# Half stage loads in two parts, and head sums by two wide instructions, in a graph network kernel

**Profile.** One profiled execution on the slowest core, in us unless ns is written; L12 is line 12 of the kernel. 1 busy time (PEld: TensorE's weight loads), 2 busy tenths in 40 slices (PEclk: granted clock), 3 DMA queues, 4 the chain that ended last, 5 costly groups with the idle time before them and its releaser, 6 DMA issues. The chain is left out here.

```text
span 6130.0 us, 163442 instructions
## 1 busy us (share of the span) xinstructions
PE 4679.0 (76%) x32887; PEld 3096.0 (51%) x32888; DVE 4665.2 (76%) x27594; ACT 3981.5 (65%) x10577; POOL 3854.2 (63%) x5381
## 2 busy tenths in 40 slices
PE   1377777777777777388888888888658888885799
PEld 0144444444444444255555555555335565554799
DVE  6588887787888787399999999999867777767233
ACT  3366666666666666388888888888767777776000
POOL 2277777777777777566666666666457777775000
PEclk8598888888889888699999999999879999997899
DMA  8767666666666666543333344334247777774898
GB/s 217 249 226 235 229 228 219 232 221 221 206 214 211 215 207 213 176 100 101 100 101 101 99 101 101 100 100 101 72 139 217 216 224 221 214 221 130 320 362 338
DMA packets 913880, 1148.58 MB, mean 187 GB/s; under 512 B 268468, under 2 KB 775459, under 8 KB 894916
## 3 DMA queue, kind: packets, MB, share of 16 engines
q1 hardware_dynamic: 785592, 743.62, 42.4%
q0 software_dynamic: 88560, 319.28, 13.9%
q10 hardware_dynamic: 39580, 84.01, 3.6%
HBM read 716.98 MB, written 429.60 MB: 187 GB/s over the span
## 5 line engine op out<-in xcount | busy, mean ns | idle before, releaser
L912 POOL DMA_INDIRECT rows<-rowS,idx x1616 | 1739.6, 1077 | 518.3 <-issue 511.2
L1632 POOL TENSOR_SCALAR one<-io128b,bufh 128x128 bf16<-128x128 bf16 x912 | 745.5, 817 | 697.8 <-DMA bufh<-rows 696.3
L2397 PE MATMUL psm<-msg,onem 128*128 128x260 f32 x3648 | 915.6, 395 | 202.2 <-issue 164.5
L1172 PE MATMUL psa<-one_c,one_s 128*128 128x392 bf16 x2352 | 577.3, 358 | 555.5 <-ACT cnts L1058 521.0
L2318 POOL TENSOR_TENSOR msg<-oj,heads 128x512 f32<-128x512 f32 x760 | 800.6, 1076 | 202.7 <-DMA oj<-rows 171.2
L1671 DVE CUSTOM_DVE_ANT_1 junk<-bufh,attb 128x128 bf16<-128x128 f32 x3648 | 924.5, 289 | 0.0
L2397 PEld LDWEIGHTS psm<-msg,onem 128*128 128x128 f32 x3648 | 649.5, 190 | 467.9 <-issue 391.3
L1666 DVE CUSTOM_DVE_ANT_0 junk<-bufh,attb 128x64 bf16<-128x64 f32 x3648 | 727.6, 235 | 106.8 <-ACT bufh L1714 104.6
L986 DVE TENSOR_TENSOR one_c<-ioc,pairS 128x1176 bf16<-128x1176 f16 x784 | 600.3, 766 | 265.0 <-DMA pairS<-pairs 164.6
L1754 PE MATMUL pre<-P3h,oneT 128*128 x5472 | 758.2, 275 | 0.0
L1710 ACT ACTIVATE lg<-pre 128x512 f32<-128x512 f32 x912 | 545.2, 598 | 220.9 <-PE pre L1754 208.5
(11 more groups left out here) (306 smaller groups left out, 9181.4 us busy)
## 6 DMA issues: line engine op xcount, KB each, us to landing
oj<-rows SPq DMA_DIRECT2D x912, 256.0 KB
bufh<-rows SPq DMA_DIRECT2D x912, 196.0 KB, 2.8
adj<-adj SPq DMA_DIRECT2D x70, 1568.0 KB, 9.5
adj<-cnts ACTq DMA_DIRECT2D x49, 1568.0 KB
eaS<-in_edge_attr_dram SPq DMA_DIRECT2D x201, 256.0 KB
low<-dlow SPq DMA_DIRECT2D x202, 252.0 KB
adj_early<-adj SPq DMA_DIRECT2D x28, 1568.0 KB, 8.8
rows<-blanktail POOLq DMA_DIRECT2D x20, 1620.0 KB, 43.1
```

Source lines behind the costliest of these rows:

```text
L912: eng.indirect_dma_start(out=m["rows"][h], out_offset=bass.IndirectOffsetOnAxis(ap=idx[s][:, k:k + 1], axis=0), in_=rows[s][:, k, :], in_o ...
L1172: mm = eng.matmul(psa[r][:, 0:z.GC], one_s[r][:, k, :], one_c[r][:, k, :], start=(k == 0), stop=(k == GT - 1))
L1632: eng.tensor_scalar(one[j % PRE][:, 1, :], m["io128b"][:, :], buf[j][:, 1, 0, LANE:LANE + 1], 0.0, ALU.add, ALU.is_equal).then_inc(second_ ...
L2397: mm = eng.matmul(psm[j][:, 0:C + H], one[q][:, k, :], msg[q][:, k, :], start=(k == 0), stop=(k == UT - 1))
```

**Starting point.**

| | before |
|---|---|
| median of 3 runs | 6138.52 us |
| lowest to highest | 6136.78 to 6140.14 us |
| profiled execution, own time | 6131.71 us |
| profiled execution, span | 6130.0 us |
| TensorE, share busy | 76% |
| VectorE, share busy | 76% |
| ScalarE, share busy | 65% |
| GpSimd, share busy | 63% |
| DMA, mean over the span | 187 GB/s |
| `rows` scatter, L912 on GpSimd | 1616 instructions, 1739.6 us busy, 518.3 us idle before them |
| `bufh` load, L1620 | 912 issues of 196 KB, 2.8 us from issue to landing |

**Task.**

```python
def _L0_gnn_ref(x, edge_attr, W, att, bias, bn_gamma, bn_beta, edge_index):
    act = jax.nn.softplus
    i, j = (edge_index[0], edge_index[1])          # i = src, j = dst
    x_i = x[i]
    x_j = x[j]
    out_i = act(jnp.concatenate([x_i, edge_attr], -1) @ W).reshape(-1, HEADS, DIM)
    out_j = act(jnp.concatenate([x_j, edge_attr], -1) @ W).reshape(-1, HEADS, DIM)
    alpha = act((jnp.concatenate([out_i, out_j], -1) * att).sum(-1))
    ...  # alpha normalised over all edges (mean, variance, gamma, beta), act again
    alpha = segment_softmax(alpha, i, N_NODES)
    msg = out_j * alpha[:, :, None]
    aggr = jax.ops.segment_sum(msg, i, num_segments=N_NODES)
    return aggr.mean(1) + bias

x = _layernorm(x + _L0_gnn_ref(x, edge_attr_64, ..., edge_index), axis=-1)
x = _layernorm(x + _L1_gnn_ref(x, edge_index, ...), axis=-1)   # two normalised graph convolutions and a relu
```

**Patch.** In the spread stage the sixteen multiply-and-reduce instructions of a step (64 elements each) become, for each half step, one multiply over 4 rows of 128 elements into an fp32 buffer and one reduction of that buffer; the one-hot work of the next step is placed between multiply and reduction. In the half stage the load of 196 floats a row is split: 128 floats of `out_j` still go to `buf`, the 68 floats behind them go to a new tile `side`, six buffers too. The `side` load is issued four units ahead and waits only until the copies and comparisons that read the buffer have been made; GpSimd and VectorE wait for `side` where they waited for the whole row, and the head sums wait for `out_in` as well.

```diff
@@ -40,6 +40,7 @@
 DOT = C + D + 2
 LANE = C + D + 1
 RW = DOT + DOTS
+AHEAD = 4
 NR_BUF = 4
 GQ = GB // NR_BUF
 CODE = 1024
@@ -747,7 +748,8 @@
         win = [sb(ctx, f"win{j}", [P, C], bf16) for j in range(2)]
         lg = [sb(ctx, f"lgS{h}", [P, 2, 2 * C], fp32) for h in range(2)]
         att_row = sb(ctx, "att_row", [P, H, D], fp32)
-        weighed = sb(ctx, "weighed", [P, K, DOTS, D], bf16)
+        weighed = [sb(ctx, f"weighed{h}", [P, K // 2, DOTS, D], fp32) for h in range(2)]
+        multiplied = sem(ctx, "multiplied")
         att_row_in = sem(ctx, "att_row_in")
         dotted = [sem(ctx, f"dotted{h}") for h in range(2)]
         pair = [sb(ctx, f"pairS{q}", [P, GT, 2, WIDE], fp16) for q in range(GQ)]
@@ -999,16 +1001,23 @@
                 columns(b, s, q)
                 lanes(b, s, q)
 
-            def dots(b, s, part):
+            def multiply(b, s, part):
 
                 t = step(b, s)
                 eng.wait_ge(out_ready[part], t + 1)
-                for k in range(part * K // 2, (part + 1) * K // 2):
-                    for n in range(DOTS):
-                        ins = eng.tensor_tensor_reduce(weighed[:, k, n, :], rows[s][:, k, n * D:(n + 1) * D],
-                                                       att_row[:, n, :], 1.0, 0.0, ALU.mult, ALU.add,
-                                                       rows[s][:, k, DOT + n:DOT + n + 1])
-                ins.then_inc(dotted[part], 1)
+                wait(eng, dotted[part], t)
+                n = K // 2
+                eng.tensor_tensor(weighed[part][:, :, :, :].rearrange("p k n d -> p k (n d)"),
+                                  rows[s][:, part * n:(part + 1) * n, 0:DOTS * D],
+                                  att_row[:, None, 0:DOTS, :].rearrange("p k n d -> p k (n d)")
+                                  .to_broadcast([P, n, DOTS * D]), ALU.mult).then_inc(multiplied, 1)
+
+            def add_up(b, s, part):
+
+                n = K // 2
+                eng.wait_ge(multiplied, 2 * step(b, s) + part + 1)
+                eng.tensor_reduce(rows[s][:, part * n:(part + 1) * n, DOT:DOT + DOTS], weighed[part][:, :, :, :], AX.X,
+                                  ALU.add).then_inc(dotted[part], 1)
 
             def body(b, s, h=1):
                 nxt = later(b, s, 1)
@@ -1025,10 +1034,14 @@
                     windows(*nxt)
                 if dense(b):
                     adj(b, s, 3)
-                dots(b, s, 0)
+                multiply(b, s, 0)
                 if dense(nxt[0]):
-                    adj(*nxt, 0)
-                dots(b, s, 1)
+                    columns(*nxt, 0)
+                add_up(b, s, 0)
+                multiply(b, s, 1)
+                if dense(nxt[0]):
+                    lanes(*nxt, 0)
+                add_up(b, s, 1)
 
             def blocks(b, h):
                 for s in range(NR_BUF):
@@ -1570,7 +1583,8 @@
     n_it = NU // BU
     with ExitStack() as ctx:
         P3 = sb(ctx, "P3h", [P, HB, PARTS, C], bf16)
-        buf = [sb(ctx, f"bufh{j}", [P, UT, 2, RW], fp32) for j in range(BU)]
+        buf = [sb(ctx, f"bufh{j}", [P, UT, 2, C], fp32) for j in range(BU)]
+        side = [sb(ctx, f"side{j}", [P, UT, RW - C], fp32) for j in range(BU)]
         one = [sb(ctx, f"one{q}", [P, UT, P], bf16) for q in range(PRE)]
         eaC = [sb(ctx, f"eaC{q}", [P, UT, D], fp32) for q in range(2)]
         eaT = [sb(ctx, f"eaTh{q}", [P, P], fp32) for q in range(2)]
@@ -1587,9 +1601,9 @@
         def sems(name, n=BU):
             return [sem(ctx, f"{name}{j}") for j in range(n)]
 
-        row_in, ea_kept, one_ready, second_ready, x_turned, o_turned, x_evac, o_evac, pre_ready, exp_done, sp_ready, \
+        side_in, out_in, ea_kept, one_ready, second_ready, x_turned, o_turned, x_evac, o_evac, pre_ready, exp_done, sp_ready, \
             sp_read = (sems(s) for s in (
-                "row_in", "ea_kept", "one_ready", "second_ready", "x_turned", "o_turned", "x_evac", "o_evac",
+                "side_in", "out_in", "ea_kept", "one_ready", "second_ready", "x_turned", "o_turned", "x_evac", "o_evac",
                 "pre_ready", "exp_done", "sp_ready", "sp_read"))
         att_in = sem(ctx, "att_in")
         parts_in = sem(ctx, "parts_in")
@@ -1614,10 +1628,23 @@
             for n in range(2):
                 eng.dma_start(attb[:, 1 - n, :, :], att[:, :, n * D:(n + 1) * D].to_broadcast([P, H, D]))\
                    .then_inc(att_in, 16)
+            def load_side(i, j, h):
+                wait(eng, ea_kept[j], i)
+                wait(eng, one_ready[j], i)
+                eng.dma_start(side[j][:, :, :], tiles(i, j, h)[:, :, C:RW]).then_inc(side_in[j], 16)
+
+            def load_out(i, j, h):
+                wait(eng, sp_read[j], i)
+                eng.dma_start(buf[j][:, :, 0, DOTS * D:C], tiles(i, j, h)[:, :, DOTS * D:C]).then_inc(out_in[j], 16)
+
             def body(i, h):
                 for j in range(BU):
-                    wait(eng, sp_read[j], i)
-                    eng.dma_start(buf[j][:, :, 0, DOTS * D:RW], tiles(i, j, h)[:, :, DOTS * D:RW]).then_inc(row_in[j], 16)
+                    load_out(i, j, h)
+                    if not (last(i) and j + AHEAD >= BU):
+                        load_side(*seg(i, j + AHEAD, BU), h)
+
+            for j in range(AHEAD):
+                load_side(0, j, 0)
 
             paired_parts(eng, z.its, body)
 
@@ -1626,18 +1653,18 @@
             def body(i, h):
                 for j in range(BU):
                     o, c = before(i, j, PRE, BU)
-                    eng.wait_ge(row_in[j], (i + 1) * 16)
+                    eng.wait_ge(side_in[j], (i + 1) * 16)
                     wait(eng, o_turned[o], c)
                     eng.sem_inc(keeping, 1)
-                    eng.tensor_scalar(one[j % PRE][:, 1, :], m["io128b"][:, :], buf[j][:, 1, 0, LANE:LANE + 1], 0.0,
+                    eng.tensor_scalar(one[j % PRE][:, 1, :], m["io128b"][:, :], side[j][:, 1, LANE - C:LANE - C + 1], 0.0,
                                       ALU.add, ALU.is_equal).then_inc(second_ready[j], 1)
                     eng.tensor_copy(m["sums"][:, 0:1 + DOTS, span((i * BU + j) * UT, UT)],
-                                    buf[j][:, :, 0, LANE:DOT + DOTS].rearrange("p k n -> p n k"))\
+                                    side[j][:, :, LANE - C:RW - C].rearrange("p k n -> p n k"))\
                        .then_inc(begun_sums, 1)
                     o, c = before(i, j, 2, BU)
                     wait(eng, x_turned[o], c)
                     eng.sem_inc(keeping, 1)
-                    eng.tensor_copy(eaC[j % 2][:, :, :], buf[j][:, :, 0, C:C + D]).then_inc(ea_kept[j], 1)
+                    eng.tensor_copy(eaC[j % 2][:, :, :], side[j][:, :, 0:D]).then_inc(ea_kept[j], 1)
 
             paired_parts(eng, z.its, body)
 
@@ -1647,14 +1674,15 @@
 
                 q = j % PRE
                 o, c = before(i, j, PRE, BU)
-                eng.wait_ge(row_in[j], (i + 1) * 16)
+                eng.wait_ge(side_in[j], (i + 1) * 16)
                 wait(eng, o_turned[o], c)
-                eng.tensor_scalar(one[q][:, 0, :], m["io128b"][:, :], buf[j][:, 0, 0, LANE:LANE + 1], 0.0,
+                eng.tensor_scalar(one[q][:, 0, :], m["io128b"][:, :], side[j][:, 0, LANE - C:LANE - C + 1], 0.0,
                                   ALU.add, ALU.is_equal).then_inc(one_ready[j], 1)
 
             def finish(i, j):
                 q = j % 2
                 o, c = before(i, j, 2, BU)
+                eng.wait_ge(out_in[j], (i + 1) * 16)
                 eng.wait_ge(sp_ready[j], i + 1)
                 wait(eng, sp_read[o], c)
                 if j == 0:
```

**Forecast.** It took GpSimd's scatters to bound the spread stage (0 us change) and VectorE, with gaps, the half stage (90 us saved): 6138 - 90 = 6048 us, range 5985 to 6115 us.

**After the run.** The kernel now needs 0.66% more time.

The changed kernel takes 6174.91 us (median of 8 runs, 6165.37 to 6185.94) against 6136.27 us before (8 runs). The ratio is 1.0066 with a 95% interval of 1.0054 to 1.0077: it is 39 us slower. The profiled execution took 6165.47 us, its span is 6163.8 us.

The account below looks back on a forecast made before the run.

Parts of the forecast that it names:

- Where the spread stage is bound: Spread stage: GpSimd sets the pace, 288 scatters with 0.30 us gaps fill 400 us; VectorE has about 2.2 us free a step.
- The cost of the wide instructions on VectorE: Spread stage: four wide instructions at 0.7 us each, 2.8 us a step, about what the sixteen small ones occupy.
- I forecast 0 us here, give or take 30 us for contention: Spread stage: the change there costs or saves 0 us, with 30 us either way for contention with GpSimd.
- The rival it named: Spread stage: four wide instructions a step each stretch a scatter from 0.96 to 1.35 us; 315 us more; slower: chance 0.07.
- The later release of the scatters meets a queue that is already behind: Spread stage: releasing scatters later costs nothing, since GpSimd's queue is already behind; part of the 0 us.
- ends VectorE's waits behind a late chain, 101 us: Half stage: the early `side` load removes VectorE's waits behind TensorE and ScalarE, 96.4 us in 1750, scaled to 101 us.
- gives 11 us of that back: Half stage: some gaps come back because TensorE and ScalarE are busy too, leaving 90 us saved of 101 us.
- The floor of "VectorE's busy time": Half stage: its time can't fall below VectorE's busy time, 1.81 us a unit.
- its 170 us: Half stage: the saving over 912 units if the stage reached the floor of VectorE's busy time.
- Twice the number of loads: Half stage: splitting the load adds DMA work, but the DMA share is only 0.39.

**Why the prediction was wrong.**

It forecast 6048 us (5985 to 6115) and a gain of 90 us, all of it in the half stage; the kernel took 6175 us and became 39 us slower. The main cause is contention in the spread stage: VectorE's new wide multiply keeps GpSimd's scatter instructions waiting, and they set that stage's pace. With the spread stage's change alone the kernel took 89 us more than before; with the multiply replaced by a one-input instruction of the same length in the same place it took 6 us more. The half stage's change alone gained 50 us.

- **Where the spread stage is bound: right.** The prediction read that scatters fill GpSimd's time, 288 of them with their 0.3 us issue gaps in 400 us, and that VectorE has about 2 us a step to spare. After the change that still holds, and the idle time before the scatters didn't move (518.3 to 517.6 us).
- **The cost of the wide instructions on VectorE: right.** It estimated 0.7 us each; they took 0.68 to 0.69 us. Off the path this was worth nothing.
- **"I forecast 0 us here, give or take 30 us for contention": this step failed.** Scatters went from a mean of 1077 to 1128 ns, 83 us in 1616. The prediction took the wide instructions as an even exchange for the small ones, since they keep VectorE busy about as long, and gave no working for the 30 us. What the traces show to count is where VectorE lets a scatter in. Before, a small head sum began every 0.15 us, none of the 311 scatters that began inside a run of them took over 1.02 us, and none at all took over 2.0 us. Now a multiply of 0.69 us has comparisons before and behind it, up to four two-input instructions run on end, and there are 60 scatters of 2.0 to 3.1 us. Their time above 0.96 us comes to 97 us; that of all the others comes to 175 us, where all 1616 together had 189 us before.
- **The rival it named was the right one, with the wrong share.** As its strongest way to slower it named contention in the spread stage and priced a stretch of 0.39 us for each of four wide instructions a step, 315 us. Only the multiply does it; beside the wide reductions scatters waited for 0.1 us in all. The cost comes to 0.2 us for each of the 404 multiplies, 83 us. A chance of 0.07 was too low for a mechanism whose victim was the engine that sets the pace, and whose stretched cases (1.35 us beside 0.96) were already on view: they made up 189 us of the stage before the change.
- **Order mattered more than it said.** "The later release of the scatters meets a queue that is already behind" was true, but placing a one-hot comparison between multiply and reduction made the unbroken stretch longer. With the spread stage's change alone and the reduction right behind the multiply the loss was 32 us, not 89.
- **The half stage: mechanism right, size off.** It forecast that loading the edge attributes and the place early ends VectorE's waits behind a late chain, 101 us, and gives 11 us of that back. The early load took VectorE's waits away as forecast: its idle time fell from 0.177 us a unit (123.4 us of 1400 in 699 units) to 0.068 (49.1 us in 722 units), 99 us over 912 units against the 101 us forecast. What was mis-sized is what comes back: 11 us forecast, but VectorE's busy time rose from 1.826 to 1.871 us a unit, 41 us. That makes 58 us; the stage became 56 us shorter, and with its change alone the kernel took 50 us less. The floor of "VectorE's busy time" had been taken as fixed. (Its rows hold 597 instructions of GpSimd and so 199 units, a busy time of 1.82 us each, where it wrote 600 and 1.81; its 170 us stand.) The 128-column head sum rose from 289 to 302 ns, because more of them are stretched beside GpSimd's comparison: with the half stage's change alone 666 of 2892 took over 0.33 us, all beside it, against 173 of 2798 before, of which 76 beside it. GpSimd is busy for 1.28 us a unit before and after, so it isn't that it works more, but when; it no longer waits 632 us for loads, and how that moved its comparison beside the head sums isn't shown. With GpSimd's comparison cut to a quarter of its columns, in one run, the head sum fell back to 289 ns and the busy time to 1.82 us.
- **Twice the number of loads: no harm, as said.** The half stage's DMA share rose from 0.39 to 0.47, and no engine waited for a load in the middle of the stage.

Without the spread stage's loss the measured time would have lain in the range: with the half stage's change alone the kernel took 6083 us.

What stays open is which of VectorE's instruction changes lets a scatter in. Among scatters of 1.3 to 2.0 us the wait mostly ends where a 1176-column comparison hands over to the next instruction (132 of 149), even to one with two inputs. The 60 longest ignore two or three such changes; 43 end at the reduction, and 17 at the end of the multiply, behind which VectorE stands idle. The one-input stand-in is also another kind of instruction, so whether the second input or the kind does it is open; a multiply with one input outside SBUF wasn't tried.

**What to carry to other kernels.**

Where GpSimd issues indirect DMAs and sets the pace, VectorE's free time isn't free for every instruction: check what runs beside the scatters, and whether it forms long unbroken runs of two-input instructions. Many small instructions can be better neighbours than a few wide ones of the same total time, and a reduction between two-input instructions is a place where the other engine got in here. If some scatters are stretched already, that is time that can perhaps be won: here 189 us in the stage before the change, which nothing here tried to remove. When a wait is removed from a helper engine that slows the bound engine's instructions, part of the gain can come back as longer instructions. And time the parts of a change one by one: here one gained 50 us and the other lost 89.

**What the runs showed of the hardware.**

A GpSimd `DMA_INDIRECT` of 128 rows took 0.96 us undisturbed, with 0.30 us between two. It was stretched to as much as 3.08 us beside VectorE `tensor_tensor` instructions in an unbroken run, and its 0.96 us of work then began within 0.05 us of the moment when a `tensor_reduce` took over (43 of the 60 scatters over 2.0 us) or when the multiply ended and VectorE stood idle (17). Beside runs of 64-element multiply-and-reduce instructions, one every 0.15 us, 311 scatters took at most 1.02 us.

The Trainium skill, page "SBUF — State Buffer", section "Who interferes with whom", states that a VectorE instruction with two SBUF inputs contends with a GpSimd instruction that reads SBUF, and that `tensor_reduce` never does on this chip. The runs agree: 89 us lost with the two-input multiply, 6 us with a reduction in its place, beside which scatters waited for 0.1 us in all. The same section says that `tensor_tensor` didn't stall GpSimd's DMAs, and marks as inferred that descriptor generation needs only the write side. Here the measurement says otherwise: scatters were stalled by `tensor_tensor`, and the measurement decides. That it is the scatter's reading of its indices that waits would fit the section, but no run here isolates it.
